# ScalarE's tanh in the update loop of a graph-plus-FFN kernel: one slot further ahead of silu, high part and low copy

## The diff under test

In ScalarE's slot function of the update loop the high part and the low copy move from lag 3 to lag 4 and silu from lag 2 to lag 3, while tanh stays at lag 0. ScalarE's cyclic order of the four operations stays as it was: high part of unit m, silu of m + 1, low copy of m, and then the tanh, which was that of m + 3 and is now that of m + 4. The ring of four tanh buffers and the orders of the other engines are as they were.

```diff
-                if live(3):
-
-                    m = j - 3
+                if live(4):
+
+                    m = j - 4
                     q, r = (m % 2) * 2, m % GR
                     act.wait_ge(f_tp, m0 + m + 1)
                     freed(act, f_mm, m0 + m - GR + 1)
                     nc.scalar.activation(g_hi[:, r], ps[:, q:q + 2].rearrange("p b (t c n) -> p (b t) c n", t=2, c=CB),
                                          ACT.Copy).then_inc(f_hi, 1)
-                if live(2):
-                    m = j - 2
+                if live(3):
+                    m = j - 3
                     act.wait_ge(f_u, m0 + m + 1)
                     nc.scalar.activation(state[:, m % UNITS], state[:, m % UNITS], ACT.Silu,
                                          scale=1.0 / GAIN).then_inc(f_g, 1)
-                if live(3):
-
-                    m = j - 3
+                if live(4):
+
+                    m = j - 4
                     q, r = (m % 2) * 2, m % GR
                     act.wait_ge(f_sub, m0 + m + 1)
...
                     nc.scalar.activation(th[:, m % TR], state[:, m % UNITS], ACT.Tanh,
                                          scale=1.0 / GAIN).then_inc(f_t, 1)
 
-            scan_slots(act, SLOTS, UNITS, (0, 2, 3), slot)
+            scan_slots(act, SLOTS, UNITS, (0, 3, 4), slot)
```

## What the kernel has to compute

```python
def step(h, _):                              # 30 times on (64 * 256, 256) rows
    h = h + 0.01 * jnp.tanh(h)
    h = h * jax.nn.sigmoid(h)
    h = _layernorm(h, ln_w, ln_b)
    h = jnp.einsum('bsc,dc->bsd', h, W) + b
    return (h, None)

x = x + _L0_gnn_ref(_layernorm(x, axis=-1), adj, L0_gnn_W, L0_gnn_a)   # graph attention
x = x + _L0_ffn_ref(_layernorm(x, axis=-1), L0_ffn_ln_w, L0_ffn_ln_b, L0_ffn_W, L0_ffn_b)
```

## Baseline

| | |
|---|---|
| median of 3 runs | 4586.39 us (4581.07 to 4588.59) |
| profiled execution, time and span | 4581.57 us, 4579.8 us |
| busy share of the span | PE 96%, PEld 93%, DVE 96%, ACT 79%, POOL 80% |
| VectorE's waits for `rstd` (L813 for L372), whole span | 112.1 us in 391 waits |
| POOL sum L379, one | 2.41 us |
| POOL `rstd` power L372, one | 1.65 us |
| DVE new state L813, the four of a unit between batches | 1.64 us |
| DVE residual sum L841, one, median | 1.23 us |

### Profiler output for the unedited kernel

The page is one execution under the profiler, slowest core; times in us unless marked ns, Lnnn a source line. Parts: engine busy times, 40 slices in busy tenths (PEclk is TensorE's granted clock), DMA queues, the critical chain, the costliest instruction groups (busy, mean ns, idle before and its releaser), DMA issues.

```text
span 4579.8 us, 107029 instructions
## 1 busy us (share of the span) xinstructions
PE 4382.3 (96%) x36300; PEld 4268.9 (93%) x36300; DVE 4403.5 (96%) x9464; ACT 3625.5 (79%) x5378; POOL 3677.0 (80%) x2704
## 2 busy tenths in 40 slices
PE   7898897999999998999999989999999899999998
PEld 6777786999999998999999989999999899999998
DVE  7999998999999999999999999999999999999999
ACT  5777775788888876888888868888888688888886
POOL 4676665788888886888888868888888688888886
PEclk9999997999999999999999999999999899999999
DMA  1222223000000001000000020000000100000001
GB/s 57 70 69 69 72 69 112 9 0 0 0 0 0 0 9 64 0 0 0 0 0 0 0 73 0 0 0 0 0 0 0 37 0 0 0 0 0 0 0 37
DMA packets 87702, 85.51 MB, mean 19 GB/s; under 512 B 4720, under 2 KB 87536, under 8 KB 87664
## 3 DMA queue, kind: packets, MB, share of 16 engines
q1 hardware_dynamic: 87664, 85.08, 5.9%
HBM read 51.51 MB, written 33.55 MB: 19 GB/s over the span
## 4 chain that ended last, share of the span: by engine, by line
PE 81%; DVE 11%; issue 6%; POOL 1%; DVEq 1%; ACT 0%; DMA 0%; SPq 0%; POOLq 0%; ACTq 0%
PE ps L488 57%; PE ps L506 19%; PE ps L519 3%; DVE x_sb L678 3%; DVE nmx L703 1%; DVE x_st L739 1%; PE ps L435 1%; DVE g_st L748 1%; DVE hn L723 1%; DVE mxl L698 1%; DVE state L813 1%; DVE state L784 1%; DVE neg L731 0%; PE ps L470 0%; DVE st L803 0%
## 5 line engine op out<-in xcount | busy, mean ns | idle before, releaser
L379 POOL TENSOR_TENSOR state<-state,th 128x1024 f32<-128x1024 f32 x960 | 2313.3, 2410 | 499.7 <-ACT th L613 499.7
L488 PE MATMUL ps<-w_hi,g_hi 128*128 128x256 f32 x7680 | 2230.3, 290 | 2.8 <-DVE g_lo L793 2.8
L488 PE MATMUL ps<-w_lo,g_hi 128*128 128x256 f32 x7680 | 2144.8, 279 | 0.0
L488 PE MATMUL ps<-w_hi,g_lo 128*128 128x256 f32 x7680 | 2141.7, 279 | 0.0
L813 DVE SCALAR_TENSOR_TENSOR state<-ps,rstd,c_bc 128x256 f32<-128x256 f32 x3840 | 1585.8, 476 | 122.8 <-POOL rstd L372 112.1
L593 ACT ACTIVATE g_hi<-ps 128x1024 fp32r<-128x1024 f32 x960 | 988.7, 1030 | 699.2 <-PE ps L506 699.2
L488 PEld LDWEIGHTS ps<-w_hi,g_hi 128*128 128x128 f32 x7680 | 1455.7, 190 | 3.2 <-DVE g_lo L793 3.2
L488 PEld LDWEIGHTS ps<-w_lo,g_hi 128*128 128x128 f32 x7680 | 1458.1, 190 | 0.0
L488 PEld LDWEIGHTS ps<-w_hi,g_lo 128*128 128x128 f32 x7680 | 1453.6, 189 | 0.0
L803 DVE BATCH_NORM_STATS2 st<-state 128x6 f32<-128x512 f32 x1920 | 1256.5, 697 | 0.0
L506 PE MATMUL ps<-ident,state 128*128 128x128 f32 x7680 | 1017.8, 276 | 91.9 <-issue 56.0
(11 more groups left out here) (81 smaller groups left out, 2847.5 us busy)
## 6 DMA issues: line engine op xcount, KB each, us to landing
xin<-in_x SPq DMA_DIRECT2D x64, 256.0 KB, 2.7
xres<-in_x SPq DMA_DIRECT2D x64, 256.0 KB, 2.6
x_scratch<-xres SPq DMA_DIRECT2D x64, 256.0 KB, 2.2
x_sb<-x_scratch SPq DMA_DIRECT2D x32, 512.0 KB, 8.7
out<-x_sb SPq DMA_DIRECT2D x32, 512.0 KB, 2.9
gw<-in_L_gnn_W SPq DMA_DIRECT2D x1, 256.0 KB, 2.6
a_bc<-in_L_gnn_a SPq DMA_DIRECT2D x1, 256.0 KB, 4.0
adj_i<-in_adj SPq DMA_DIRECT2D x1, 256.0 KB, 4.3
```

The lines of the kernel that those rows point to most:

```text
L379: nc.gpsimd.tensor_tensor(state[:, u], state[:, u], th[:, j % TR], ALU.add).then_inc(f_u, 1)
L488: last = nc.tensor.matmul(ps[:, q + t // 2, t % 2 * C:(t % 2 + 1) * C], g[:, r, t, c], w[:, c], start=(n == 0), stop=(n == len(parts) - 1))
```

## On the chip

Run time stayed within half a per cent, up by 0.16%.

The changed kernel takes 4591.94 us (median, 4590.31 to 4595.59) against 4584.39 us before (4581.07 to 4588.59): the ratio is 1.0016, with a 95% interval of 1.0009 to 1.0023. So it is slower by 7.5 us, which is within 0.2%. The profiled spans are 4579.8 us before and 4589.0 us after, 9.2 us apart. This small difference is made of two larger ones of opposite sign.

What follows compares the result with a forecast made beforehand. TensorE was taken to bound the kernel inside batches, VectorE between them. Close to nothing gained inside, plus 5 to 10 us of second collisions at the turns, less the small gain, gave 4590 us, range 4575 to 4613.

Steps and rivals of the forecast that it cites:

- a gain inside the batches: Inside a batch: VectorE's waits, 112.1 us over the span, go but bring close to nothing, since TensorE sets the pace.
- a loss at the turns: Between batches: the present 24 us of overlap loss stays, and 5 to 10 us more come, less about 4 us.
- The ScalarE part: ScalarE in the update loop: cyclic order unchanged, its waits are for TensorE, so nothing is added or removed on that path.
- a longer start: At the start of the update loop: about one tanh, 1 us, is lost.
- The earlier `rstd`: GpSimd inside a batch: `rstd` of a pair ready about 2 us sooner, VectorE's 6.2 us of waits in 200 us go.
- The second collision: At the turns: a pair's second GpSimd sum also precedes VectorE, 2.4 us per pair; one in six to one in three expected.
- the first overlap: At the turns: a pair's first GpSimd sum overlaps every second unit's normalising for 1.8 to 2 us, the same loss.
- The small gain in the first unit of a turn: First unit of each turn between batches: may win about 1.5 us, some 4 us in all.

## Looking back

### Why the prediction was right in the time and wrong in three of its terms

The main cause of the measured outcome, 7.5 us more, is the contention at the three turns between batches, where VectorE finishes the units of one batch and starts those of the next: there the changed kernel lets two of GpSimd's sums run back to back beside VectorE's normalising, which takes 5.30 us in place of 3.40, and a turn takes 63.9 us in place of 55.4, 25.5 us for three. Between the turns the change gives 17.9 us back. The forecast was 4590 us (4575 to 4613) and most likely no change beyond 0.2%; the measured 4591.94 us, against 4584.39 before, fits both. That is luck in good part: a gain inside the batches that the forecast put at nothing and a loss at the turns that it put far too low nearly cancel.

**The ScalarE part held.** The change lets ScalarE's tanh run one slot further ahead of its other operations. The forecast said that ScalarE's cyclic order stays the same and that only GpSimd's phase moves. With GpSimd's `rstd` moved one slot later too, and ScalarE's change kept, the kernel took 4586.74 us against 4584.47 us before, which is the same. The 1 us that the forecast counted for a longer start did not show: from the first normalising to the first new state it is 28.2 us before and 28.3 us after.

**The earlier `rstd` held, its worth did not.** The forecast said that `rstd` would come earlier and VectorE's waits for it would go; they went from 112.1 us to nothing in the list. It also said that "TensorE does not wait for VectorE there", so that they bring close to nothing. This step failed. The timeline of the kernel before shows the link (columns: start, us, engine, line, operation):

```profile
2502.17 1.66 DVE L813 SCALAR_TENSOR_TENSOR state<-ps,rstd,c_bc 128x256 f32<-128x256 f32 x4 [0.37 <-POOL rstd L372]
2503.75 0.95 DVE L793 TENSOR_TENSOR g_lo<-ps,g_hi 128x768 fp32r<-128x768 f32 x1
2504.75 1.09 PE L506 MATMUL ps<-ident,state 128*128 128x128 f32 x8
```

The new state starts 0.37 us late for `rstd`; the low part L793 behind it ends at 2504.70; and the transposes, which need that low part read out of their PSUM banks, start at 2504.75. The list of waits books nothing to this, since matmuls that take 0.28 us each start every 0.12 us, and a later start of the next one leaves no idle time in the rows. It shows in the chain of waits of the same kernel, where the eight transposes take 0.99 us here and 0.87 us where nothing holds them, and twelve matmuls 1.42 or 1.38 us:

```profile
2501.03 0.87 PE ps L506 x8
2501.90 1.38 PE ps L488 x12
...
2504.86 0.99 PE ps L506 x8
2505.85 1.42 PE ps L488 x12
```

In the same stretch of the chain after, all of them take 0.87 and 1.38 us:

```profile
2501.92 0.87 PE ps L506 x8
2502.80 1.38 PE ps L488 x12
...
2505.76 0.87 PE ps L506 x8
2506.64 1.38 PE ps L488 x12
```

and the low part has over a microsecond to spare:

```profile
2503.54 0.95 DVE L793 TENSOR_TENSOR g_lo<-ps,g_hi 128x768 fp32r<-128x768 f32 x1
...
2505.60 1.04 PE L506 MATMUL ps<-ident,state 128*128 128x128 f32 x8
```

That the wait was the cause, and not something beside it, was shown with the kernel before in which the new state takes a constant in place of `rstd` and does not wait (the result is then another one): 4547.14 us against 4584.47.

**The second collision was under-sized.** The forecast saw that both sums of a pair would run back to back, gave the first overlap the same 2 us as before, and priced a second one at 2.4 us for each of twelve pairs but expected one in six to one in three of them. So it counted 5 to 10 us for them. All twelve came. Each cost 1.9 us (5.30 less 3.40), 7.6 us a turn and 23 us in all. The share of units that collide twice was the term that was mis-sized, and the forecast had no term for what a longer turn leaves behind it: in the three stretches of 100 us behind the turns TensorE issued 2527 matmuls in place of 2582, in the first 5 us of one of them at a granted clock of 0.50 in place of 1.00.

**The small gain in the first unit of a turn did not come.** The forecast gave it 1.5 us a turn. The first normalising did fall from 3.4 to 1.38 us, but the fourth collision only moved to the eighth unit, and the first residual sum, which now runs beside a sum of GpSimd for longer, rose from 1.66 to 2.50 us, 0.8 us more a turn (in the kernel before it was this row):

```profile
2649.26 1.66 DVE L841 SCALAR_TENSOR_TENSOR x_sb<-state,x_sb 128x1024 f32<-128x1024 f32 x1
```

7.6 and 0.8 make 8.4 of the 8.5 us by which a turn is longer.

That it is the overlap was shown by letting the turn's two VectorE operations, the residual sum and the normalising, read PSUM in place of SBUF (the result is then another one): the first turn then takes 50.98 us with the order of before and 51.01 us with the changed one, and the changed kernel is the faster by 31 us, 4540.53 against 4571.42.

The mechanism agrees with what the Trainium skill states in "SBUF — State Buffer", section "Who interferes with whom": VectorE and GpSimd share a pair of SBUF ports, held as an exclusive lock for a whole instruction, which a VectorE instruction needs in a two-port mode or with two SBUF inputs. Here the four normalising operations and the residual sum (both inputs in SBUF) stretch beside GpSimd's sums, single instructions of the normalising to 2.36 and 2.42 us, which is about the length of one sum (2.41 us), while the new state (L813), with its tensor from PSUM and `c_bc` from SBUF, stays between 457 and 485 ns in all 3840 instructions of the changed kernel.

The experiments also brought more than the traces of before and after led to expect. With the turns equal the two orders are 31 us apart, against 17.9 us between the turns of the kernels as they are. Most of this can be found in the traces. First, the stretches behind the turns: with the turns' operations on PSUM the changed kernel issues 861 matmuls in each of the three stretches of 100 us, at a granted clock of 1.00. That is 56 more in all than in the changed kernel as it is, or 6 us at 0.115 us each.

```profile
2683.90:2783.90 100.00, 99.00 (x861) 98.82 (x862) 99.37 (x187) 82.84 (x104) 84.86 (x52) 1.00 0.14 44
```

Second, the pace further inside a batch: a unit takes 3.801 us in the changed kernel, 3.792 us in the same with the turns' operations on PSUM, and 3.782 us in the kernel before without the wait. The step from 3.801 to 3.792 makes 8 us over some 900 units. It cannot come from the turns: from 1000 to 1600 us, ahead of the first turn, where the two programs run the same instructions, they already issue 5206 and 5220 matmuls. Of the 0.019 us between 3.801 and 3.782, about 0.011 lies at TensorE's subtraction, which needs ScalarE's high part. From its start to the next matmul it takes 0.12 us in some units and 0.20 to 0.21 us in others, as these two rows of the changed kernel's chain show:

```profile
2443.31 0.21 PE ps L519
...
2458.66 0.12 PE ps L519
```

From 1000 to 1600 us it takes the longer time in four of the eight units of a step in the changed kernel, always the last four, and in three of eight in the kernel before without the wait. In just these units ScalarE starts the high part 0.39 us after the start of the last transpose instead of 0.31. Why it does so, what sets the number of such units, and why two programs with the same instructions in the first batch differ there, stays open.

### What to carry to other kernels

A TensorE that is busy 99.9% in the profile may still be held a little in every unit: its waits hide under pipelined matmuls. Compare the length of one and the same group of instructions in the chain from unit to unit (0.87 against 0.99 us), and follow a late engine through the buffers that it must release. When an operation is moved so that GpSimd runs ahead, ask which VectorE instructions work on SBUF alone in each stage: two sums behind one another both caught the same group of VectorE instructions here (5.30 us), where of two sums apart only one did (3.40 us). Count also what a longer stall leaves in the stretch behind it. A change that pays in the steady loop can lose it all in the few units where another mix of instructions runs.

### What the runs showed of the hardware

- VectorE's `tensor_scalar` of 128x256 float32 takes 0.41 us from SBUF and 0.54 us from PSUM (medians 407 and 538 ns). Beside GpSimd's sums the one from SBUF took up to 2.56 us, and the one from PSUM never over 0.546 us. At a stage where the two engines overlap the slower form gave the shorter turn, 51.0 us against 55.4.
- Two sums of GpSimd back to back hold up a group of four short VectorE operations for most of both: two of the four operations last 2.36 and 2.42 us, so the second sum gets in between the first operation and the second. The four took 5.30 us where they take 1.38 alone, and the two sums themselves lost little: 5.29 us at a turn against 4.76 inside a batch.
- Behind 6.25 us without a matmul, at the end of a turn, TensorE's granted clock was 0.50 (1.2 GHz) in the next 5 us, and matmuls of 256 columns started 0.21 us apart where they start 0.12 us apart at 1.00. With the same order and a turn of 51.0 us the clock was 1.00 there.
